# Expert choice with bf16 0/1 matrices and values in three bf16 parts, and a reordered start of two stages

**Profiler page.** The page is one execution under the profiler, slowest core; times in us unless marked ns, Lnnn a source line. Parts: engine busy times, 40 slices in busy tenths (PEclk is TensorE's granted clock), DMA queues, the critical chain, the costliest instruction groups (busy, mean ns, idle before and its releaser), DMA issues.

```text
span 831.4 us, 16256 instructions
## 1 busy us (share of the span) xinstructions
PE 642.3 (77%) x5189; PEld 536.7 (65%) x5192; DVE 591.6 (71%) x2593; ACT 546.7 (66%) x1229; POOL 342.5 (41%) x414
## 2 busy tenths in 40 slices
PE   6768855679969777777777643564998899999998
PEld 6545543457659766666666532363987566999998
DVE  7866899457961899999999999577315677333342
ACT  6565647588855677887887722141446977878775
POOL 5643134446623576776776764353003341000000
PEclk9788955569999999999999955585999899999999
DMA  4233500000031000000000120000042000000000
GB/s 127 30 45 63 170 1 0 0 1 2 1 68 36 1 2 1 2 1 2 1 2 1 39 54 10 1 1 1 1 116 87 2 2 1 6 5 4 8 4 7
DMA packets 34322, 18.87 MB, mean 23 GB/s; under 512 B 12038, under 2 KB 30526, under 8 KB 34238
## 3 DMA queue, kind: packets, MB, share of 16 engines
q1 hardware_dynamic: 34237, 17.84, 9.1%
HBM read 13.63 MB, written 0.52 MB: 17 GB/s over the span
## 4 chain that ended last, share of the span: by engine, by line
DVE 42%; PE 39%; ACT 9%; issue 5%; POOL 4%; DVEq 0%; ACTq 0%; POOLq 0%
DVE sb_shared L2102 16%; DVE sb_v L2093 12%; PE bank L1176 7%; PE bank L1184 7%; PE bank L880 3%; PE bank L891 2%; PE bank L800 2%; ACT sb_k_st L1388 2%; PE bank L1261 2%; PE bank L777 2%; PE bank L751 2%; PE bank L1005 1%; POOL sb_q_st L573 1%; ACT sb_p_sb L1468 1%; DVE sb_shared L2254 1%
## 5 line engine op out<-in xcount | busy, mean ns | idle before, releaser
L2102 DVE MATCH_REPLACE8 sb_shared<-sb_v,sb_shared 128x128 f32<-128x128 f32 x512 | 137.5, 294 | 0.0
L2093 DVE MAX8 sb_v<-sb_shared 128x8 f32<-128x128 f32 x512 | 112.3, 292 | 2.9 <-ACT sb_shared L1557 0.2
L545 POOL TENSOR_TENSOR sb_rstd<-sb_ve,sb_minus_half 128x1 f32<-128x1 f32 x48 | 26.7, 558 | 202.8 <-DVE sb_ve L1790 196.7
L1034 PE MATMUL bank<-sb_w,sb_hT 128*128 128x128 f32 x512 | 70.4, 281 | 30.2 <-ACT sb_id_rep L1566 30.1
L1650 ACT ACTIVATE sb_k_part<-bank,sb_b_col 128x128 f32<-128x128 f32 x256 | 70.8, 389 | 26.5 <-PE bank L1176 26.3
L1034 PEld LDWEIGHTS bank<-sb_w,sb_hT 128*128 128x128 f32 x512 | 63.6, 194 | 34.6 <-ACT sb_hT L1535 34.2
L1957 DVE TENSOR_REDUCE sb_mx<-bank 128x4 f32<-128x512 f32 x96 | 65.6, 683 | 25.2 <-PE bank L800 24.9
L2198 DVE SCALAR_TENSOR_TENSOR sb_x_res<-bank,sb_gates,sb_x_res 128x128 f32<-128x128 f32 x64 | 22.5, 351 | 71.8 <-PE bank L1184 71.8
L1474 ACT COPY sb_pt_sb<-bank 128x512 f32<-128x512 f32 x96 | 57.1, 594 | 23.7 <-PE bank L880 21.7
L1005 PE MATMUL bank<-sb_ctx_tok,sb_w 128*128 128x128 f32 x512 | 71.2, 284 | 1.7 <-DVE sb_x_res L2002 1.7
L1965 DVE TENSOR_TENSOR sb_p_sb<-bank,sb_mx 128x512 f32<-128x512 f32 x96 | 66.0, 687 | 5.0
(11 more groups left out here) (312 smaller groups left out, 1579.0 us busy)
## 6 DMA issues: line engine op xcount, KB each, us to landing
sb_w<-in_L_ffn_w SPq DMA_DIRECT2D x16, 256.0 KB, 5.8
sb_w<-in_L_ffn_W SPq DMA_DIRECT2D x16, 256.0 KB, 4.9
sb_k_st<-sb_k_part SPq DMA_DIRECT2D x48, 64.0 KB
sb_w<-in_L_ffn_W_down SPq DMA_DIRECT2D x2, 456.0 KB
sb_w<-in_L_ffn_W_up SPq DMA_DIRECT2D x1, 682.0 KB
sb_ctx_tok<-in_ctx SPq DMA_DIRECT2D x1, 512.0 KB, 4.2
sb_x_res<-in_x SPq DMA_DIRECT2D x1, 512.0 KB, 5.5
sb_k_st<-sb_k_part SPq DMA_DIRECT2D x16, 32.0 KB
```

What stands on the lines that cost most here:

```text
L1034: ins = pe.matmul(Y_BANK[1][:, 0:D], hT[:, e % 2, c, :], w2[:, e, c, :], start=(c == 0), stop=(c == NC - 1))
L2093: found[j] = own.mark(dve.max(v8[:, r, j, rnd, :], src[:, r, j, :]))
L2102: taken[j] = own.mark(dve.match_replace(sel[:, r, j, :], v8[:, r, j, rnd, :], src[:, r, j, :], TAKEN))
```

**Old kernel.**

- median of 3 runs: 837.61 us
- profiled execution: 833.11 us, span 831.4 us
- mean granted TensorE clock: 0.883 of full speed
- PE busy: 642.3 us (77%)
- VectorE (DVE) busy: 591.6 us (71%)
- ScalarE (ACT) busy: 546.7 us (66%)
- GpSimd (POOL) busy: 342.5 us (41%)

**Computes.**

```python
x = x + _L0_xattn_ref(_layernorm(x), ctx, ctx)
x = x + _L0_ffn_ref(_layernorm(x), ...)            # bit0
x = x + _L1_xattn_ref(_layernorm(x), ctx, ctx, ...)   # attn1
x = x + _L1_ffn_ref(_layernorm(x), ...)            # moe1
x = x + _L2_xattn_ref(_layernorm(x), ctx, ...)     # attn2
x = x + _L2_ffn_ref(_layernorm(x), ...)            # ecr2, ec2
x = x + _L3_xattn_ref(_layernorm(x), ctx, ctx, ...)   # attn3
x = x + _L3_ffn_ref(_layernorm(x), ...)            # moe3

def _L2_ffn_ref(x, Wr, br, W_up, b_up, W_down, b_down):
    xf = x.reshape(n_tok, h)                       # 1024 x 128
    Sm = softmax(xf @ Wr + br, axis=-1)
    G_t, idx_t = top_k(Sm.T, n_tok // E)           # 128 tokens for each of 8 experts
    tokens = xf[idx_t.T]
    mid = silu(einsum('keh,ehf->kef', tokens, W_up[group]) + b_up[group])
    out = einsum('kef,efh->keh', mid, W_down) + b_down
    return zeros_like(xf).at[idx].add(G[..., None] * out)
```

**Modification.** The tensor `places` shares the memory of `k_st`, piece by piece. The 0/1 matrices, their turned copies, the slot numbers and `slot_row` become bf16. Tokens with scores (`x_parts`) and weighted outputs (`y_part`) are each written as three bf16 parts whose sum is the f32 value, and `gather` and `scatter` do three products for one. The bias of `down` becomes a row of ones in `h2` against a row of the weights. The four pieces of `k_st` are filled at three times. Turning the first 7 token blocks moves into the last step of attn2, and the value projection behind the scores' transposition; the first two query blocks of attn1 are prepared inside the last step of bit0.

```diff
+        selT = places[:, 0, :].bitcast(BF16).rearrange("p (g b t) -> p g b t", g=NG, b=B)
+        picks = places[:, 2, :].bitcast(BF16).rearrange("p (e b t) -> p e b t", e=E, b=B)
+        x_parts = places[:, 3, 0:2 * B * P].bitcast(BF16)[:, 0:3 * B * XP].rearrange("p (i n) -> p i n", i=3)
@@ GpSimd: bitffn step, expert choice
+                    if has(0) and not has(1):
+                        split("attn1", 0, 0)
+            pool.wait_ge(x_high, 1)
+            pool.tensor_tensor(x_rest, flat, x_parts[:, 0, :], ALU.subtract).then_inc(x_left, 1)
+            pool.wait_ge(x_left, 1)
+            pool.wait_ge(x_mid, 1)
+            pool.tensor_tensor(x_parts[:, 2, :], x_rest, x_parts[:, 1, :], ALU.subtract).then_inc(x_low, 1)
@@ TensorE: attn2, last step
+                        if (b, g) == (B, 3):
+                            pe.wait_ge(s["pt"], of(at, "pt", B - 1, NG))
+                            token_turn("ecr2", 0, HB)
+                            token_turn("ecr2", HB, B - 1)
@@ TensorE: bitffn step
+                    if has(0) and not has(1):
+                        turn_first(0)
+                        project_first(0)
+                        turn_first(1)
...
+                    if has(0) and not has(1):
+                        pe.wait_ge(s["xnT"], of("attn1", "xnT", 1))
+                        project_first(1)
+                        scores("attn1", 0, 0, 0)
@@ TensorE: choose_tokens
-                project_values(3, PT_BANK)
                 pe.wait_ge(prob_ready, 1)
...
                 pe.matmul(bank[3][:, 0:P], ones_b[:, :], before_b[:, :], start=True, stop=True).then_inc(slot_row_ps, 1)
+                project_values(3, PT_BANK)
@@ TensorE: gather
                         for b in range(B):
-                            ins = pe.matmul(bank[e % 2][:, 0:XP], picks[:, e, b, :].bitcast(F32), xp8[:, b, :],
-                                            start=(b == 0), stop=(b == B - 1))
+                            for i in range(3):
+                                ins = pe.matmul(bank[e % 2][:, 0:XP], picks[:, e, b, :],
+                                                x_parts[:, i, XP * b:XP * (b + 1)],
+                                                start=(b == 0 and i == 0), stop=(b == B - 1 and i == 2))
@@ TensorE: turn_picks
-                            ins = pe.transpose(bank[6 + half][:, P * j:P * (j + 1)], picks[:, e, HB * half + j, :].bitcast(F32),
-                                               ident[:, :])
+                            ins = pe.transpose(halfword(bank[6 + half])[:, P * j:P * (j + 1)],
+                                               picks[:, e, HB * half + j, :], ident_b[:, :])
@@ TensorE: down
-                        pe.matmul(y, ident[0:E, e:e + 1].to_broadcast([E, P]), b2_sb[:, 0, :], start=True, stop=False)
-                        for c, n in enumerate(FROWS2):
-                            ins = pe.matmul(y, h2[g % 2][0:n, c, P * i:P * (i + 1)], wd2[0:n, c, e, :],
-                                            start=False, stop=(c == NC2 - 1))
+                        for c in range(NC2):
+                            ins = pe.matmul(y, h2[g % 2][0:FC2, c, P * i:P * (i + 1)], wd2[0:FC2, c, e, :],
+                                            start=(c == 0), stop=(c == NC2 - 1))
@@ TensorE: scatter
-                        ins = pe.matmul(bank[4 + b % 2][:, 0:D], selT[:, e, b, :].bitcast(F32), y_slots[:, e, :],
-                                        start=(e == 0), stop=(e == E - 1))
+                        if b == 0 and e % EGRP == 0:
+                            pe.wait_ge(y_low, e // EGRP + 1)
+                        for i in range(3):
+                            ins = pe.matmul(bank[4 + b % 2][:, 0:D], selT_of(e, b, b + 1).rearrange("p b t -> p (b t)"),
+                                            y_part(i, e), start=(e == 0 and i == 0), stop=(e == E - 1 and i == 2))
@@ ScalarE: keys, tokens
             def place_rest(b):
-                act.wait_ge(back_ps, b + 1)
-                act.wait_ge(k3_first, b + 1)
-                place_keys(3, b, 1, GH)
+                act.wait_ge(gathered_ps, E)
+                act.wait_ge(selT_ps, 2 * E)
+                place_keys(3, b, 2, GH)
...
+                act.copy(x_parts[:, 0, :], flat).then_inc(x_high, 1)
+                act.wait_ge(x_left, 1)
+                act.copy(x_parts[:, 1, :], x_rest).then_inc(x_mid, 1)
@@ ScalarE: expert_choice, groups 0 to 2
                         silu(g)
+                        for b in range(3 * g, min(3 * g + 3, B)):
+                            place_keys(3, b, 1, 2)
@@ VectorE: choose_tokens (values(3) stood ahead of the 16 rounds)
-                values(3)
...
+                values(3, halves=(0,))     # behind ec_diag
...
+                values(3, halves=(1,))     # behind ec_marks
@@ VectorE: expert_choice
+                def split_outputs(g):
+                    dve.wait_ge(y_high, g + 1)
...
+                        ins = dve.scalar_tensor_tensor(y_rest[:, i, :], bank[5][:, D * i:D * (i + 1)], xg[:, e, D + e:D + e + 1],
+                                                       y_part(0, e), ALU.mult, ALU.subtract)
...
+                    dve.tensor_copy(y_first[:, 1, pair, :], y_rest[:, :, :]).then_inc(y_mid, 1)
+                    dve.wait_ge(y_mid, g + 1)
+                    dve.tensor_tensor(y_last[:, pair, :], y_rest[:, :, :], y_first[:, 1, pair, :], ALU.subtract)\
+                       .then_inc(y_low, 1)
```

More of the change, by code:

```diff
@@ L142, in build @@
         ctxT = sb("ctxT", [P, T])
+        with nc.sbuf_tensor("sb_places", [P, GH, NG * B * P], F32) as places:
+            pass
         k_st = sb("k_st", [P, GH, NG, B, P], F32R)
@@ L216, in build @@
         ys = id_rep[:, 0:2, :, :].rearrange("p g a f -> p g (a f)")
[L217 to L220, removed]
+        slot_row = id_rep[:, 2, :, :].rearrange("p a f -> p (a f)").bitcast(BF16)[:, 0:P]
+        selT = places[:, 0, :].bitcast(BF16).rearrange("p (g b t) -> p g b t", g=NG, b=B)
+        picks = places[:, 2, :].bitcast(BF16).rearrange("p (e b t) -> p e b t", e=E, b=B)
+        x_parts = places[:, 3, 0:2 * B * P].bitcast(BF16)[:, 0:3 * B * XP].rearrange("p (i n) -> p i n", i=3)
+        x_rest = places[:, 3, 2 * B * P:2 * B * P + B * XP]
+        y_first = pt_sb[:, :, :, :].rearrange("p a j k -> p (a j k)").bitcast(BF16)\
+            .rearrange("p (i e d) -> p i e d", i=2, e=E)
+        y_last = oT_sb[:, :, :].rearrange("p g q -> p (g q)").bitcast(BF16).rearrange("p (e d) -> p e d", e=E)
+        y_rest = ys
         w1 = sb("w1", [P, E, F])
@@ L340, in build @@
         gathered_ps, gathered = sem("gathered_ps"), sem("gathered")
+        x_high, x_mid, x_low, x_left = sem("x_high"), sem("x_mid"), sem("x_low"), sem("x_left")
+        y_high, y_mid, y_low, y_left = sem("y_high"), sem("y_mid"), sem("y_low"), sem("y_left")
+        h2_ones = sem("h2_ones")
         xgT_ps, xgT_ready = sem("xgT_ps"), sem("xgT_ready")
@@ L357, in bit_input, with selT_of, y_part @@
             return PT_BANK[1 - p][:, 256:256 + P // 2].bitcast(BF16)
+        def selT_of(e, b0, b1):
+            return selT[:, e // 2, b0:b1, P * (e % 2):P * (e % 2 + 1)]
+        def y_part(i, e):
+            return y_first[:, i, e, :] if i < 2 else y_last[:, e, :]
         def raw_keys(b):
@@ L549, in step @@
                 def step(b, p, has):
+                    if has(-1):
+                        if has(1):
+                            pool.wait_ge(s["xn"], of(ph, "xn", b + 1))
+                        split_keys(1, b - 1, 1 - p)
                     if has(2):
                         scale_of(ph, b + 2, p)
-                    if has(0) and not has(1):
+                    if has(1) and not has(2):
                         for k in range(LAG):
                             scale_of("attn1", k, k)
-                    if has(-1):
-                        split_keys(1, b - 1, 1 - p)
+                    if has(0) and not has(1):
+                        split("attn1", 0, 0)
                 pool.wait_ge(k_placed, 1)
@@ L694, in attention @@
                         scale_of(ph, b, b)
-                split(ph, 0, 0)
+                if not scaled:
+                    split(ph, 0, 0)
                 bring_values(ph, 0, 0)
@@ L716, in _ @@
                                    ALU.pow).then_inc(rstd_all_ready, 1)
+            for i in range(2):
+                pool.memset(h2[i][0:FC2, NC2 - 1, :], 1.0).then_inc(h2_ones, 1)
+            flat = p_sb[:, :, :, :].rearrange("p g j k -> p (g j k)")[:, 0:B * XP]
+            pool.wait_ge(x_high, 1)
[3 more added lines that the diff above has]
+            pool.tensor_tensor(x_parts[:, 2, :], x_rest, x_parts[:, 1, :], ALU.subtract).then_inc(x_low, 1)
             pool.wait_ge(k_placed, 16 * PLACES * 2 + 1)
@@ L764, in turn_input @@
                 pe.wait_ge(s["xn"], of(ph, "xn", b))
-                if next_keys and not (isinstance(b, int) and b < 3):
+                if next_keys:
```

(94 more changed lines are left out.)

30 lines of the change are left out of this document (18 added, 12 removed).

**Outcome.** Faster: a run takes 2.9% less time than it did.

The changed kernel takes 812.63 us (median of 4 runs, 811.47 to 814.37) against 837.50 us (836.04 to 839.02): a ratio of 0.9705, interval 0.9677 to 0.9733, or 24.9 us less. The prediction said 816 us with a range of 807 to 827. The profiled executions have spans of 831.4 and 811.7 us, only 19.7 us apart: the one of the kernel before took 833.11 us, 4.4 us under the median of its timed ones, and the one of the changed kernel 813.74 us, 1.1 us over its median. One execution of the kernel with the old order and f32 scatter (in the experiments) took 3,057 us; it is left out, that kernel is told by its other three times, and it has no line in the table of stages, since its profile is of that execution.

A forecast was written before the change was run, and what follows sets the result against it. The prediction took TensorE as the bound where the change acts most, in the expert stage and scatter. Its terms, 7.5 - 1 + 3 + 4.5 + 3 + 5 = 22 us, gave 816 us, range 807 to 827.

The forecast's parts named there:

- TensorE bounds the expert stage: Expert stage: cheaper gather products and turns and no bias products save 7.5 us together, less about 1 us of added work.
- The bias products: Expert stage, `down`: eight bias products, 16 instructions of some 109 ns, go, saving 1.7 us.
- What the split of outputs and ScalarE's extra work add: Expert stage: ScalarE's key placing and VectorE's splitting add about 1 us, only behind the last pair.
- Scatter and keys: Scatter: 64 products at about 190 instead of 232 ns, 3 us; keys off the third layer's way, 3 plus 1.5 us.
- Choosing tokens: Choosing tokens: moving the value projection, which mostly covered a wait, gives 1 us and the early turns 2 us.
- The second attention: Before the second attention's first scores: projection, copy and split go into the tail of the stage before, 5 us.
- The other way, TensorE at half clock in the expert stage: Waits on ScalarE halve TensorE's clock: about 27 us of work cost 54, about 848 us; slower by over 0.2%: 0.03.

**Why the prediction was right, and where its terms were not.**

The 24.9 us have two main causes. TensorE bounds the expert stage (from the first 0/1 matrix to the first scatter product) and has less to do there, which shortens the stage from 42.7 to 33.3 us. And in three places work ahead of the next stage was taken off the path: the stages with the second attention, the choosing of tokens and the third layer's keys (these together with the shorter scatter) are 5.9, 3.4 and 4.9 us shorter; of the 5.9 about 3.4 is the new order's, as said below. With f32 gathers, f32 turns and the bias product put back the kernel took 821.8 us (9.2 more), with all the old order put back 825.7 us (13.1 more), against 812.6 with neither.

- **TensorE bounds the expert stage: right.** It was predicted that 7.5 us less work would shorten the stage by 6.5 us. The mechanism held; the stage fell by 9.3. Sixteen turns of 109 ns became 56 ns, a gather product of 232 ns became three of 59 ns. The Trainium skill (FP8 and Floating Point Precision, TensorE Precision Notes) says that true FP32 takes four passes through the array; the trace agrees, with 232 ns for the f32 product and 59 for one bf16 pass, so three exact parts cost three quarters. The Trainium skill (TensorE: Matmul & The Clock Gate, Back-to-back issue gap) has about 81 ns for one product of 128 columns in a stream of loads and products; 192 of those would be an estimated 15.5 us, no less than the 14.8 before. The trace has 2.84 us for 48, and the measurement decides.
- **The bias products: the term that was mis-sized.** They were put at 16 instructions of 109 ns, 1.7 us. With this product alone put back the stage is 4.1 us longer and the kernel takes 816.8 us. The trace of the kernel before showed it: the bias took 0.41 us for two instructions and the six behind it 0.86, where twelve without it take 1.35.
- **What the split of outputs and ScalarE's extra work add: somewhat low.** It was put at 1 us. TensorE's shorter work in the stage, 3.5 us for gathers, 3.4 for turns and 4.8 for the bias (0.6 us for each of 8 experts), is 11.7 us and 9.3 arrived, so 2.4 us were lost: 0.4 to placing keys there (with the keys placed after the scatter again the stage is 32.9), the rest to waits in the first pair, where ScalarE loads its table for 1.28 us, and around the last outputs, where TensorE waits 0.9 and 1.4 us.
- **Scatter and keys: one gain counted twice.** 3 us for shorter scatter products and 4.5 us for the keys were added, 7.5 in all, and 4.9 came. Before, two limits lay side by side in the 16.2 us from the first scatter product to the first scores: ScalarE's placing, which is what the chain of waits went through, and TensorE, busy for 15.9 of 16.1 us. Shorter products alone leave the placing: with the scatter in bf16 and the keys placed late it took 15.6 us. With both gone it took 13.0 us, and then the bf16 scatter sets it. The two share 3.2 us, and the 1.5 us predicted inside the attention were 1.7. What early keys alone would bring, with an f32 scatter, was not run; the busy TensorE lets expect little.
- **Choosing tokens: right.** Predicted 3 us, measured 3.4 in the trace; with it alone undone the kernel took 815.9 us, 3.3 more. The prediction had 1 us for the value projection and 2 for the early turns; no run separates them.
- **The second attention: the mechanism right, the size in part luck.** Predicted 5 us. Its first scores start 4.8 us earlier after the end of the first attention, and the stage up to moe1 is 5.9 us shorter. But a kernel with the old order and the same instructions there was 3.1 us shorter than the kernel before in that stage (142.8 against 145.9 us), mostly where it had TensorE's full clock and the kernel before did not (1.00 against 0.83 from 180 to 200 us). With the early start alone undone the stage grew by 3.4 us and the time by 4.9, to 817.6 us. So the early start is worth about 3.4 us by the stage. The rest of the 5.9 is no more than what the same instructions differ by, and goes with the clock; why the clock differed is not shown.
- **The other way, TensorE at half clock in the expert stage: did not come.** The granted clock was 0.95 there; only its first gather ran slow, 4.42 us for what takes 2.84 later, as it did before (5.32 against 3.71).

The terms sum to 22 us and the stages to 23.5. The predicted time is 3.4 us too high, in range, since errors cancel, which is luck: the expert stage brought 2.8 us more than forecast, above all by the bias, and scatter and keys 2.6 us less. Of the 1.4 us between the stages' 23.5 and the timed 24.9 no cause is shown; it is within what single runs of one kernel differ by. The kernel before took a median of 836.3 us in 21 further executions beside the experiments, which would make the gain 23.6 us.

**What to carry to other kernels.**

If one operand of an f32 product is exact in bf16, as a 0/1 matrix is, three bf16 parts of the other give an f32 product for three quarters of the time, and turning the matrix costs half; worth it where TensorE sets the pace. Before adding up gains, ask which engine ends each wait, and which would end it next: two changes to the same wait (keys and scatter here) don't add. And read the cost of a small product by the start of what follows it, not by its count of instructions.

**What the runs showed that was not expected.**

- **A product of 8 rows among products of 114.** Its two instructions take 0.41 us and the six behind it 0.86, where instructions of one shape follow each other at 0.112 us (twelve in 1.35). Folded into a row of the neighbouring product it costs nothing more: 0.6 us saved for each expert. Whether the step in rows or the repeated column read as its operand does it was not tried.
- **A whole run's time goes with its mean granted clock.** In 21 executions beside the experiments the kernel before took 832.1 to 835.3 us where its mean granted clock was 0.887 to 0.889, and 835.3 to 839.0 us where it was 0.874 to 0.885. A stage's time or a run's must be read with its clock before it is put down to a change of a few us.
- **VectorE gains nothing from bf16 in the compare that writes the 0/1 matrices.** 128 x 1024 elements from two repeated operands, before and after:

```profile
L2288 DVE TENSOR_TENSOR sb_k_st<-sb_id_rep,sb_lg_all 128x1024 fp32r<-128x1024 f32 x2 | 2.4, 1222 | 0.0
```

```profile
L2377 DVE TENSOR_TENSOR sb_places<-sb_id_rep,sb_r_mask_b 128x1024 bf16<-128x1024 bf16 x8 | 9.3, 1219 | 0.0
```

  The Trainium skill (VectorE: DVE Perf Modes, The perf-mode tier table) gives a tensor_tensor of bf16 in SBUF twice the speed of f32, and the same page (What auto-detection actually checks) asks for it that every tensor is 16-bit with step 1 or -1. Here one operand repeats a slot number along the row, which is no such step, and the mean is 1,219 against 1,222 ns: this form does not get it, as the page's condition has it. A form without the repeated operand was not run.
- **A wait of 7 to 11 us in the first attention, whose instructions are the same in both kernels,** moved one profiled span by several us (the first attention ended at 103.1 us before, at 106.8 in the changed kernel). Stages measured from its end compare better than spans do.
